# Attention operands: the load of x two batches ahead is issued at the head of a batch, in front of its stores

## The diff under test

SyncE's part of a batch begins with the load of x of two batches later, where before it ended with it. The last two batches have no such load in either kernel.

```diff
             def batch(t, first, more, load):
                 b, u = t.n, t.u
+                if load:
+                    load_x(t.plus(2))
                 for side, (which, dests) in enumerate(((SPLIT_Q, (q_st,)), (SPLIT_K, (kl_st, kr_st)))):
                     for c in range(DC):
                         sp.wait_ge(s_parts, b * NPROJ + side * DC * NH + (c + 1) * NH)
...
                 sp.wait_ge(s_vout, (b + 1) * TT)
                 sp.dma_start(v_st[heads, :, :].rearrange("h p n -> p h n"),
                              v_out[:, u, :, :, :].rearrange("p h t d -> p h (t d)")).then_inc(s_store[u], 16)
-                if load:
-                    load_x(t.plus(2))
             run(sp, batch)
```

## The program it belongs to

```python
h = _layernorm(x, axis=-1) * (1 + ca) + sa
# x = x + ga * attention(h); inside attention, per batch:
scale = 1.0 / jnp.sqrt(jnp.asarray(D_K * SCALE_FACTOR, x.dtype))
Q = _heads(x @ Wq.T + bq)
K = _heads(x @ Wk.T + bk)
V = _heads(x @ Wv.T + bv)
scores = jnp.einsum('bhqd,bhkd->bhqk', Q, K) * scale
scores = scores + c2p + p2c
probs = jax.nn.softmax(scores, axis=-1)
ctx = jnp.einsum('bhqk,bhkd->bhqd', probs, V)
```

## Where the time went without the edit

| | before |
|---|---|
| median of 3 runs | 9688.74 us |
| the profiled execution's own time | 9684.03 us |
| its span in the trace | 9682.3 us |
| granted TensorE clock, mean | 0.939 |
| PE / DVE busy, share of the span | 85% / 87% |
| ACT / POOL busy, share of the span | 58% / 52% |
| first and last start of the statistics of x | 98.5 and 439.6 us |

### Profiler output for the unedited kernel

One profiled execution on the slowest core, in us unless ns is written; L12 is line 12 of the kernel. 1 busy time (PEld: TensorE's weight loads), 2 busy tenths in 40 slices (PEclk: granted clock), 3 DMA queues, 4 the chain that ended last, 5 costly groups with the idle time before them and its releaser, 6 DMA issues. The chain is left out here.

```text
span 9682.3 us, 173958 instructions
## 1 busy us (share of the span) xinstructions
PE 8268.4 (85%) x48396; PEld 4738.3 (49%) x48396; DVE 8401.1 (87%) x13204; ACT 5602.5 (58%) x9153; POOL 4998.8 (52%) x4685
## 2 busy tenths in 40 slices
PE   5679999999999997599688888887688888888599
PEld 2356667666666665366233333333233333333366
DVE  4668888888888886799599999999599999999799
ACT  2257777777777774233466666665466656555233
POOL 0000000000000000388599999999599999999487
PEclk7789999999999998799899999999899999999799
DMA  6789888888888887211112222111122222221111
GB/s 191 252 266 284 278 283 282 282 282 282 282 280 282 280 284 224 71 42 42 72 66 78 80 80 80 72 55 75 63 78 86 89 89 89 89 75 65 46 42 41
DMA packets 1174163, 1447.35 MB, mean 149 GB/s; under 512 B 83658, under 2 KB 1053914, under 8 KB 1140992
## 3 DMA queue, kind: packets, MB, share of 16 engines
q1 hardware_dynamic: 1173824, 1444.18, 45.4%
HBM read 880.81 MB, written 564.60 MB: 149 GB/s over the span
## 5 line engine op out<-in xcount | busy, mean ns | idle before, releaser
L1964 POOL TENSOR_TENSOR mb_bx<-mb_dtu,mb_bc 128x512 f32<-128x512 f32 x2048 | 2665.2, 1325 | 7.7 <-DVE mb_hs L2064 7.4
L2207 PE MATMUL mb_y_ps<-mb_g,ident 128*128 128x512 f32 x4096 | 2189.0, 641 | 467.9 <-DVE mb_g L2024 238.1
L2251 ACT ACTIVATE mb_dA<-mb_dt,mb_a_neg 128x512 f32<-128x512 f32 x2048 | 1403.3, 689 | 1616.2 <-DVE mb_hs L2064 1080.0
L1400 POOL MEMSET f_magic<- 128x1 f32 x2 | 0.2, 99 | 3617.7 <-POOLq L127 3617.7
L2207 PEld LDWEIGHTS mb_y_ps<-mb_g,ident 128*128 128x128 f32 x4096 | 763.6, 199 | 1646.1 <-issue 726.1
L1011 ACT ACTIVATE at_tab<-at_e_ps 128x384 f32<-128x384 f32 x2064 | 1015.1, 492 | 774.9 <-PE at_e_ps L928 773.5
L1065 DVE TENSOR_REDUCE at_nmax<-at_s_ps 128x1 f32<-128x1024 f32 x1025 | 1255.4, 1225 | 35.2
L944 PE MATMUL at_pT_ps<-ident,at_probs 128*128 128x128 f32 x8192 | 1117.7, 279 | 102.5 <-ACT at_probs L1016 81.9
L1016 ACT ACTIVATE at_probs<-at_s_ps,at_nmax 128x1024 f32<-128x1024 f32 x1025 | 1142.9, 1115 | 60.4 <-DVE at_nmax L1065 39.2
L944 PEld LDWEIGHTS at_pT_ps<-ident,at_probs 128*128 128x128 f32 x8192 | 894.3, 141 | 413.2 <-ACT at_probs L1016 384.9
L2024 DVE TENSOR_TENSOR mb_g<-mb_hs,mb_bc 128x512 f32<-128x512 f32 x1472 | 996.1, 677 | 33.8 <-PE mb_y_ps L2207 32.4
(11 more groups left out here) (236 smaller groups left out, 14151.9 us busy)
## 6 DMA issues: line engine op xcount, KB each, us to landing
at_tables<-at_tab SPq DMA_DIRECT2D x1032, 384.0 KB, 3.9
at_skew<-at_tables SPq DMA_DIRECT2D x1030, 256.0 KB, 3.1
mb_bc<-mb_bc_rows SPq DMA_DIRECT2D x256, 1024.0 KB, 6.4
at_skew<-at_tables SPq DMA_DIRECT2D x773, 128.0 KB, 3.5
at_opnd<-at_q_st SPq DMA_DIRECT2D x130, 210.0 KB, 4.4
at_opnd<-at_kl_st SPq DMA_DIRECT2D x130, 210.0 KB, 4.7
at_opnd<-at_kr_st SPq DMA_DIRECT2D x130, 210.0 KB, 4.7
at_q_st<-st_parts SPq DMA_DIRECT2D x96, 256.0 KB, 3.2
```

The costliest lines, as they stand in the source:

```text
L1964: pool.tensor_tensor(bx[:, s % RINGS, :], dtu[:, c, :], bc[:, 0, n, :], ALU.mult).then_inc(s_bx, 1)
L2207: nc.tensor.matmul(y_ps[:, c % 2, :], ident[:, :], g[:, s1 % RINGS, :], start=False, stop=(n == STATE - 1)).then_inc(s_y, 1)
L2251: nc.scalar.activation(dA[:, s % DA_RING, :], dt[:, c, :], ACT.Exp, scale=a_neg[:, c, n:n + 1]).then_inc(s_dA, 1)
```

## Forecast, written ahead of the run

VectorE was taken to set the pace in the stage making the attention operands. Its waits for x, 90.7 - 47.0 = 43.7 us, come off 9688.7 us, giving 9645 us, range 9628 to 9668.

## Timing with the edit

The kernel needs nearly the same time, 0.48% less.

| | before | after |
|---|---|---|
| median | 9687.9 us (9688.74 in the runs before the prediction) | 9638.51 us |
| profiled execution, span | 9682.3 us | 9626.4 us |
| first load of x issued | 93.1 us | 81.8 us |
| first matmul of the scores | 562.8 us | 506.0 us |
| last matmul of the scores starts | 3747.9 us | 3695.9 us |

The kernel became 49.4 us faster. The ratio to the kernel before is 0.9952, 95% interval [0.9939, 0.9965], so the gain is 34 to 59 us, 46.5 us at the ratio itself. (One execution of the kernel before took 17838.1 us; the ratio leaves it out, while the median of the table counts it and would be 9687.1 us without it.)

A forecast was written before the change was run, and what follows sets the result against it.

The forecast's parts named there:

- The gap lies on the path: Operand stage, VectorE: all behind the wait for x slides with it; removing it saves 7.3 us per batch, period 45.6 us.
- A batch of lead covers the landing: Operand stage, load of x: it gets some 46 us to land where it took 10.9 us; the gap vanishes from six batches.
- SyncE and the transfers keep up: Operand stage: first store to next load takes 35.8 us, under 45.6; DMA share rises from 0.73 to about 0.85.
- The waits for V's matmuls stay: Operand stage, VectorE: its waits for V's matmuls, 42.9 us in all, should stay.
- the sum: VectorE's waits for x in the operand stage: 90.7 - 47.0 = 43.7 us come off, giving 9688.7 - 43.7 = 9645 us.
- The wait before the first batch: VectorE's longest wait for x, before the operand stage's first batch: its 47.0 us stay.
- The change acts in one stage only: Only the stage making the attention operands changes; nothing later depends on its length, so the kernel loses 43.7 us.
- The stage's end: The stage that makes the attention operands was put at about 93 to 480 us.
- The strongest way to slower: Long later stages: the shift moves TensorE's granted clock; 0.6% lost there would outweigh the gain, ending at 9703 us.

## Review

### Why the prediction was right

The main cause is the wait of VectorE for x. In the kernel before, the x of two batches ahead was the last thing that SyncE issued in a batch, right behind a 2 MB store of V, and VectorE wanted it one split later. It landed 10.8 us after its issue (median), and VectorE stood idle for 7.3 us in each of six batches, 43.7 us in all. With the load issued one batch earlier these six waits are gone from the trace. The stage that makes the attention operands, from its first load of x to the first matmul of the scores, took 424.2 us where it took 469.7, which is 45.5 us less.

- **The gap lies on the path.** The prediction held that everything behind the gap on VectorE slides with it, V's values and so the next load included, and that the period falls to 45.6 us. Right: four batches of the changed kernel took 46.1 us each, where the same four took 53.3 us each before. The 45.6 us came from a single batch of 52.9 us; from the mean of 53.3 the 7.3 us lead to 46.0. With the load moved in every second batch only, three gaps (22.0 us) stayed, and the kernel took 9671.0 us beside 9694.3 us of the kernel before: half of the gaps, about half of the gain (23.2 of 49.4 us, and 22.3 of 45.5 us in the stage).
- **A batch of lead covers the landing.** Right, and x did not land any faster: 10.7 us after its issue, for 10.8. It only was not wanted yet. With another 2 MB in front of it in the changed kernel it landed after 15.1 us, and VectorE still didn't wait.
- **SyncE and the transfers keep up.** The prediction counted 35.8 us from the first store to the next load, and a DMA share of about 0.85. Measured: 36.7 us, and 0.88 over four batches. The forecast share was a little low because it started from 0.73, read in 40 us that are not a whole batch; over whole batches it was 0.76, and 0.76 * 53.3 / 46.1 is 0.88. With 2 MB more to store in each batch the period stayed at 46.2 us, so they set no period here. Little is left beyond that: the DMA share was then 0.97, and SyncE waited for VectorE's parts only about 2 us ahead of a batch's first store, where it waited 7.6 us in the changed kernel and 14.7 us before.
- **The waits for V's matmuls stay.** Nearly: 40.5 us for 42.9. These 2.4 us were not in the sum, and with the 43.7 us they make 46.1 us, near the 45.5 us by which the stage is shorter. Why they went is not shown: they don't follow the wait for x, as the same waits were 40.3 us in the kernel with the longest gaps, that of before with V stored twice.
- **The wait before the first batch.** The prediction let its 47.0 us stay. In the trace of the changed kernel it is 36.1 us, shorter by about the 11.3 us by which x was asked for earlier. That belongs to what lies ahead of the stage, which is taken up below; the stage's 45.5 us hold nothing of it.
- **The change acts in one stage only.** For the 45.5 us that is shown; for the rest it is open. The sum gave 43.7 us less, the medians 49.4 with an interval of 34 to 59, so the two agree. In the pair of traces the spans differ by 55.9 us: 45.5 in this stage, and 11.3 ahead of its first load, where the program is the same. The attention loop was 4.8 us longer and all behind it 3.9 us shorter.
- **What lies ahead of the stage.** Most of the 11.3 us stand in one place: SyncE issued twelve transfers of a position table in 16.7 us and then waited 12.9 us for transfers to land, and in the changed kernel it was 11.0 and 8.1 us. Each kernel has one trace, so these can't tell whether this is chance or goes with the kernel. The first load of x was issued at 93.1 us in the kernel before and at 92.8 with V stored twice there, at 91.6 with every second load moved, at 86.6 with the load just in front of V's store, and at 81.8 and 84.0 in the changed kernel with V stored once and twice. The times leave little room for such an effect. With the load in front of V's store, with every second load moved, and with the changed kernel's V stored twice, the medians fell by 39.9, 23.2 and 38.8 us and the stages by 39.8, 22.3 and 37.0 us; with V stored twice in the kernel before, the median rose by 44.4 us and the stage by 42.7. For the changed kernel the ratio of 0.9952 stands for 46.5 us beside the stage's 45.5.
- **The stage's end.** The prediction put it near 480 us; the last store of V is issued at 517.5 us. No term of the sum uses it.

What the runs add is why x came so late. Moved only from behind V's store to in front of it, at most 2.8 us ahead of that store instead of a batch, the load landed after 6.4 us (median), 6.2 us of waits were left in the loop and the kernel took 39.9 us off the 9694.3 us of before. With a second store of V ahead of the load the waits grew to 80.3 us and the kernel took 9738.7 us. So it was mainly the store in front of x, not the load's own duration: of the 6.2 us by which the wait of a batch shrank with the load in front of the store, 4.4 us are the shorter landing, and about 2 us the earlier issue, which no longer stood behind SyncE's wait for V's last values.

In the Trainium skill, page "DMA: Bandwidth & Descriptors", section "Two DMAs through the same engine are not ordered", the descriptors within one queue of one DMA engine start in order, though a later one may be done before an earlier one has finished writing. The landings agree with the starting order: 6.4 us with no V store right ahead, 10.8 with one, 14.8 with two. No run here shows the order of the finished writes.

The strongest way to slower, a lower granted clock in the long later stages, did not come: the mean granted clock of the profiled executions was 0.942 after and 0.939 before, in the attention loop it was 1.00 in both, and behind the loop 0.93 in both. What moved is the clock inside the stage, from 0.76 to 0.81, where VectorE and not TensorE sets the pace.

### What to carry to other kernels

Where an engine stands idle for a load, look at the queue ahead of it: what was issued just before, how big it is, and how long after the issue the data are wanted. If the buffer is free early, issue the load before the batch's stores, at the latest before its largest one. Count only gaps on the engine that sets the period, one per batch; here 7.3 us six times was read from the waits of one engine, with the long wait before the first batch left out.

### What was not expected of the hardware

A transfer's issue can hold SyncE up. The load of x took SyncE 0.4 us with no 2 MB store right ahead, 1.3 to 2.2 us behind one such store (the kernel before and the changed one), and 5.3 to 6.1 us behind two. With none ahead:

```profile
L521 SPq DMA_DIRECT2D st_x<-x x8: 379/421/443, 86.6 to 386.0; - x8
```

This line is the kernel with the load in front of V's store (minimum, median and maximum in ns); before the change the median was 1798 ns, and with V stored twice there 5758 ns. The Trainium skill ("DMA: Bandwidth & Descriptors", section "Issuing engines are not separate DMA queues") calls the time to initiate a DMA usually small relative to the DMA itself. With one V store ahead that holds roughly (2 us of a landing of 10.8); with two, the issue took 6.03 us and the landing 14.9, and the measurement decides. A 2 MB store of V was issued in 0.4 us, and the second one right behind it in about 2 us, so the time of an issue goes here with what is already queued, not with the transfer's own size. No run here has SyncE as the pace-setter, so what this costs there is not shown.
